# Two-layer image transformer: the first layer's reciprocal sums spread four heads per step on two halves of TensorE's rows

### Which function is being tuned?

```python
scores = jnp.einsum('bhqd,bhkd->bhqk', q, k) * scale + bias[None]
probs = jax.nn.softmax(scores, axis=-1)
y = jnp.einsum('bhqk,bhkd->bhqd', probs, v)
y = y.transpose(0, 2, 1, 3).reshape(bsz, seqlen, N_HEADS * HEAD_DIM)
return y @ wo.T
...
h = h + _L0_attn_ref(_layernorm(h, axis=-1), ...)
```

### Which lines change?

TensorE issues two spreads behind one another, each with 64 rows of `sumback` and of `rsum`: even pairs on rows 0 to 63, odd ones on rows 64 to 127. Before the next two it waits until both scales are done; the output products of the two pairs follow, each in a stretch of its own. The number of stretches, the other engines' programs, the tables and the weave stay as they are.

```diff
                 pe.wait_ge(rsum_ready.sem, rsum_ready.at(i, 1))
-                for j in range(8):
-                    if j >= 2:
-                        pe.wait_ge(y0_ready.sem, y0_ready.at(i, j - 1))
-                    mm(PS[:, j % 2, 0:T], sumback[:, j, :], rsum[:, :]).then_inc(rsum_wide.sem, 1)
-                    if j >= 1:
-                        yield
-                        pe.wait_ge(y0_ready.sem, y0_ready.at(i, j))
-                        for c in range(C):
-                            mm(PS[:, 2 + c, 0:T], wo0[:, j - 1, c * P:(c + 1) * P], y0[:, j - 1, :], j == 1,
-                               False, loose=True)
-                yield
-                pe.wait_ge(y0_ready.sem, y0_ready.at(i, 8))
-                for c in range(C):
-                    m = mm(PS[:, 2 + c, 0:T], wo0[:, 7, c * P:(c + 1) * P], y0[:, 7, :], False, True, loose=True)
+                def back(j):
+                    rows = slice(64 * (j % 2), 64 * (j % 2) + 64)
+                    mm(PS[:, j % 2, 0:T], sumback[rows, j, :], rsum[rows, :]).then_inc(rsum_wide.sem, 1)
+
+                def project(j):
+                    for c in range(C):
+                        m = mm(PS[:, 2 + c, 0:T], wo0[:, j, c * P:(c + 1) * P], y0[:, j, :], j == 0, j == 7,
+                               loose=True)
+                    return m
+
+                back(0)
+                back(1)
+                for j in range(0, 8, 2):
+                    yield
+                    pe.wait_ge(y0_ready.sem, y0_ready.at(i, j + 2))
+                    if j < 6:
+                        back(j + 2)
+                        back(j + 3)
+                    project(j)
+                    yield
+                    m = project(j + 1)
                 m.then_inc(wo0_done.sem, 1)
```

### What does the profiler show before the change?

One profiled execution on the slowest core, in us unless ns is written; L12 is line 12 of the kernel. 1 busy time (PEld: TensorE's weight loads), 2 busy tenths in 40 slices (PEclk: granted clock), 3 DMA queues, 4 the chain that ended last, 5 costly groups with the idle time before them and its releaser, 6 DMA issues.

```text
span 4757.1 us, 94785 instructions
## 1 busy us (share of the span) xinstructions
PE 4203.1 (88%) x35061; PEld 3164.4 (67%) x35061; DVE 2428.9 (51%) x7052; ACT 1891.5 (40%) x4097; POOL 753.0 (16%) x1764
## 2 busy tenths in 40 slices
PE   3799999999999999999999999999999999998737
PEld 2566776766667777666677677667776766676525
DVE  3355546545555555455555554555555545554452
ACT  1344433444444444344444344444444434443201
POOL 2111111111111111111111111111111111110000
PEclk8899999999899999899999999899999989999766
DMA  2000000000000000000000000000000000000000
GB/s 75 3 4 6 5 3 6 6 6 6 3 6 6 6 3 6 6 5 4 6 6 6 3 6 6 3 6 6 6 3 6 6 6 3 3 4 3 3 31 1
DMA packets 19608, 33.75 MB, mean 7 GB/s; under 512 B 3194, under 2 KB 12896, under 8 KB 18624
## 3 DMA queue, kind: packets, MB, share of 16 engines
q1 hardware_dynamic: 10816, 19.88, 1.3%
q10 hardware_dynamic: 8448, 8.42, 0.7%
HBM read 19.80 MB, written 8.50 MB: 6 GB/s over the span
## 4 chain that ended last, share of the span: by engine, by line
PE 74%; DVE 11%; ACT 7%; issue 7%; DMA 0%; SPq 0%; POOL 0%; ACTq 0%; DVEq 0%; POOLq 0%
PE PS L687 73%; ACT t_h L1213 2%; DVE t_mtok L1575 2%; DVE t_mtok L1675 1%; ACT t_qk L1228 1%; DVE t_qr L1656 1%; DVE t_qk L1567 1%; DVE t_sq L1654 1%; ACT t_qk L1227 1%; ACT t_att L1338 1%; ACT t_qkb L1244 1%; ACT t_att L1259 1%; DVE t_qr L1658 1%; ACT t_qkb L1240 0%; DVE t_h L1720 0%
## 5 line engine op out<-in xcount | busy, mean ns | idle before, releaser
L1259 ACT ACTIVATE t_att<-PS 86x470 f32<-86x470 f32 x512 | 280.4, 554 | 346.3 <-PE PS L687 341.3
L1575 DVE TENSOR_REDUCE t_mtok<-PS 86x2 f32<-86x172 f32 (+2 forms) x768 | 311.8, 467 | 116.0 <-PE PS L687 116.0
L1675 DVE TENSOR_REDUCE t_mtok<-PS 128x2 f32<-128x512 f32 x512 | 330.2, 687 | 46.2 <-PE PS L687 25.5
L687 PE MATMUL PS<-t_qr,t_km 64*128 64x256 f32 x2048 | 333.2, 416 | 18.6 <-ACT t_att L1338 17.5
L1338 ACT ACTIVATE t_att<-PS 128x1024 f32<-128x1024 f32 x256 | 261.5, 1021 | 216.8 <-PE PS L687 216.1
L687 PE MATMUL PS<-t_qkb 128*128 128x256 bf16 (+3 forms) x2560 | 322.3, 255 | 9.0 <-DVE t_mtok L1675 1.4
L619 POOL TENSOR_TENSOR t_sq<-t_sq 128x258 f32<-128x258 f32 x256 | 173.4, 677 | 943.7 <-ACT t_sq L1229 923.2
L1303 ACT ACTIVATE t_qkb<-t_qr,t_headmask 128x256 bf16<-128x256 f32 x512 | 249.9, 506 | 170.6 <-DVE t_mtok L1675 153.3
L687 PEld LDWEIGHTS PS<-t_qk 64*86 64x86 f32 x3072 | 237.0, 166 | 100.9 <-issue 71.4
L687 PE MATMUL PS<-t_qk 64*86 64x214 f32 (+2 forms) x3072 | 296.0, 330 | 0.9 <-DVE t_z L1534 0.9
L687 PEld LDWEIGHTS PS<-t_qkb 128*86 128x86 bf16 (+2 forms) x2560 | 219.5, 115 | 113.5 <-issue 17.4
(11 more groups left out here) (329 smaller groups left out, 8675.7 us busy)
## 6 DMA issues: line engine op xcount, KB each, us to landing
t_img<-in_x SPq DMA_DIRECT2D x32, 256.0 KB, 3.0
out_tokens<-t_osb ACTq DMA_DIRECT2D x32, 172.0 KB
out_tokens<-t_osb ACTq DMA_DIRECT2D x32, 85.0 KB
t_wq<-in_wq SPq DMA_DIRECT2D x1, 1024.0 KB
t_wo<-in_wo SPq DMA_DIRECT2D x1, 1024.0 KB
t_wq<-in_ew SPq DMA_DIRECT2D x1, 1024.0 KB, 6.9
t_wo<-in_ew SPq DMA_DIRECT2D x1, 1024.0 KB, 9.0
t_ew<-in_ew SPq DMA_DIRECT2D x1, 1024.0 KB, 12.0
```

Source lines behind the costliest of these rows:

```text
L687: return pe.matmul(o, l, r, start=start, stop=stop, skip_group_check=loose)
L1259: A(pr0[:, h % 6, :], PS[0:TT, h % 2, 0:W0], ACT.Exp).then_inc(probs0.sem, 1)
L1575: m = V.tensor_reduce(mtok[0:TT, t, 96 + 2 * j:98 + 2 * j], PS[0:TT, b:b + 2, kc:kc + kn], axis=AX_X, op=ALU.max)
L1675: V.tensor_reduce(mtok1[:, :, h:h + 1], PS[:, 4 + h % 2, :].rearrange("p (t n) -> p t n", t=2), axis=AX_X, op=ALU.max).then_inc(rowmax1.se ...
```

### How long did it take before?

| what | value |
|---|---|
| time, median of 3 runs | 4728.94 us (4723.85 to 4747.61) |
| profiled execution | 4758.95 us, its span 4757.1 us |
| TensorE busy | 4203.1 us, 88% of the span |
| VectorE busy | 2428.9 us, 51% |
| ScalarE busy | 1891.5 us, 40% |
| GpSimd busy | 753.0 us, 16% |
| chain that ended last | TensorE 74%, VectorE 11%, ScalarE 7% |
| mean granted TensorE clock | 0.934 of full speed |

### Faster or slower?

Run time went up by 5.3%.

The changed kernel takes 4998.64 us (median of 4 runs, 4984.5 to 5006.59), against 4738.19 us for the kernel before in the same comparison (4 runs, 4723.85 to 4747.61): the ratio is 1.0529, 95% interval 1.0489 to 1.057. It is 260 us slower. The other 19 us are there because the profiled execution of the kernel before (4758.95 us) was slower than each of its four timed runs, which left no trace.

What follows compares the result with a forecast made beforehand. TensorE was taken to set the pace. Losses of 4.5 us in three intervals and 1.5 in the first wait, less about 1 at the end, gave 5 us in each of 31 images, 155 us: 4880 us, range 4825 to 4925.

Steps and rivals of the forecast that it cites:

- the direction: Whole kernel: slower, given a chance of 0.89, against 0.06 for faster and 0.05 for within half a per cent.
- the wait for two scales: Every second step TensorE waits for two scales with row maxima between them, cutting its overlap with VectorE: 5.0 us against 3.5.
- The step between pairs: Per pair of steps, TensorE's products, VectorE's maxima and scales and about 0.1 us of handing over: 5.0 us against 3.5.
- The terms of VectorE (1.19 + 0.33 + 1.19 + 0.41): VectorE's share of a pair of steps, in us, for maxima, scale, maxima, scale.
- the pair of spreads: TensorE, per pair of steps: two 64-row spreads running at once, put at 0.5 us in the sum.
- the output product behind it: TensorE, per pair of steps: the output product following the spreads, put at 0.87 us.
- the rate inside a long run of products on half the rows: First layer's scores on the same halves: twelve records of 214 columns in 1.04 us, 0.09 each, against 0.22 for 257 columns.
- three intervals: Three intervals between pairs of steps in the stage, each 5.0 us against 3.5, lose 4.5 us.
- The first wait: The stage's first wait ends with the second scale, at 2033.4 instead of 2031.9: 1.5 us more.
- The saving by the halves: Two 64-row spreads run at once: a pair takes 0.43 to 0.65 us, not 0.87, saving 0.2 to 0.4, four times an image.
- The end of the stage: About 1 us comes back at the end, where TensorE waited for the last maxima anyway.
- little of it is absorbed: Of the 155 us added over 31 images, little is absorbed, since TensorE is 88% busy.

### Why the direction was right and the time was not

The forecast was 4880 us, 4825 to 4925, that is 155 us more; measured were 4998.64 us, 260 more. The direction and the mechanism of the wait were right; the sum was too small. Of the 105 us missed, about 20 are two terms of TensorE that were sized too low, about 40 the granted clock in the stage and 26 the granted clock outside it, both of which the forecast put at nothing. The last 19 lie between the profiled execution before and the faster timed runs that the 260 are taken from. "Stage" is here the time from the first spread of an image to the product of `t_qr` and `t_klast` that follows its last output product, and a "round" the time from one image's first spread to the next image's.

**Main cause: the wait for two scales, and it was foreseen.** In the new order TensorE waits until VectorE has scaled two head pairs before it issues the next spreads, output product and rough product; between these two scales VectorE has row maxima to take, and its next row maxima need that very rough product. The engines take turns where they overlapped. The trace has 125 such waits of 1.4 us, 175 us. With this order alone, and every spread on all 128 rows, the kernel still took 4987.26 us, a ratio of 1.0474 where the change has 1.0529. With the halves kept and the wait for the second scale put one stretch later the stage fell from 22.58 to 16.04 us, against 15.67 before; that kernel took 4862.71 us, still 1.0208 of before, because TensorE had more time at 1.2 GHz outside the stage, 17.0 us an image against 9.7.

**The step between pairs: 5.0 us forecast, 5.23 measured at full clock.** The terms of VectorE (1.19 + 0.33 + 1.19 + 0.41) came within 0.03. Mis-sized were two of TensorE's: the pair of spreads, forecast at 0.5 us, took 0.63, and the output product behind it, forecast at 0.87, took 0.97. The forecast had taken the rate inside a long run of products on half the rows, and no price for going into that form and out of it. So three intervals lose 5.2 us and not 4.5. The first wait, forecast at 1.5 us, cost about 1.3 by what is left of the sum. With the 0.9 that come back at the end the stage loses 21.2 - 15.55 = 5.65 us at full clock where 5.0 were forecast: 175 us in the 31 images that run beside another one, and not 155. That the waits themselves add up to 175 us as well is chance, as the stage has other gains and losses beside them.

**The saving by the halves: 0.2 to 0.4 us a pair forecast, 0.23 measured,** as the difference between the 5.23 us from pair to pair with halves and the 5.46 with all rows in the same order. Only pairs showed it: with the old order and single spreads on halves the kernel took 4842.8 us, 1.0165 of before, as each step grew from 1.74 to 2.05 us.

**The end of the stage: about 1 us back forecast, 0.9 measured.** From the second to last output product to the end of the stage it was 2.44 us after (2156.86 to 2159.30) and 3.32 before (2042.56 to 2045.88), with a wait for the finished row maxima in it (timeline of TensorE before):

```profile
2042.56 1.04 PE L687 MATMUL PS<-t_y,t_wo 128*128 128x257 f32 x4
2044.31 0.71 PE L687 MATMUL PS<-t_ident,t_mtok 128*128 128x128 f32 x4 [0.71 <-DVE t_mtok L1680]
2044.86 1.03 PE L687 MATMUL PS<-t_y,t_wo 128*128 128x257 f32 x4
2045.88 1.14 PE L687 MATMUL PS<-t_qr,t_klast 128*128 128x257 f32 x4
```

**The missing term: TensorE's clock.** The forecast stopped at "little of it is absorbed" and took every instruction at full clock, without a reason. In the stage the trace after has 3.6 us at 1.2 GHz for each image, before 0.4; with the low clock in it a pair took 6.68 us and not 5.23. That makes the mean stage 22.58 and not 21.2 us, about 40 us of the total. Why it falls there stays open. With the 1.39 us of waiting partly filled by products that nobody reads, the low clock left the stage (0.3 us an image), but it grew outside it, and the round as a whole had 18.3 us of it instead of 15.1. With all rows in every spread and the waits unfilled it left the stage too (0.1 us), and the round had 12.3. So neither the idling nor the half rows alone put it in the stage; whether the two together do is not shown.

**The last 26 us lie outside the stage and their cause stays open.** There an image takes 121.58 us against 120.70, and the difference goes with the time at the lower clock, 11.5 us against 9.7. With a single extra product per image on all rows, in the kernel before, it was 121.48, with four 120.50. Ten runs of the kernel before on one chip differ by 43 us, 1.4 us a round, so a difference of this size need not come from the change at all. With the wait put one stretch later it was 123.80, and why so much was not settled.

The three terms add up: 175 us from the stage at full clock, about 40 from the clock in the stage, 26 from the clock elsewhere, 241 between the two profiled executions.

### What carries over to other kernels?

When two engines hand work to each other in a fixed order, price a merged wait by what stands behind it: here it held back a rough product that the other engine needed, and the stage lost 5.6 us an image although a pair of spreads itself took 0.13 us less. Two half-row products save something only as neighbours, and the change of form has a price to be read from a lone one. Where TensorE is the bottleneck and idles in a new place, give the range room for its clock: 9 to 18 us a round were at 1.2 GHz in these traces, and outside the stage each such us cost about half a us.

### What did the runs show of the hardware?

A lone product of 64 rows among products of 128 rows took about 0.74 us, 0.63 to the next start and 0.10 more in the output product beside it, where one of 128 rows took 0.44; both have 257 columns in 32-bit floats. Two on different halves took the same 0.63 + 0.10 together. The Trainium skill has a rule for this on its page "TensorEngine Tiling (Array Packing)", section "Key Properties": changing the tiling mode, not just the tile, drains TensorE. The trace is in line with it: the 0.3 us appear where the form changes from 128 rows to 64 and back, once for a lone product and once for a pair.

The same kernel repeated on one chip had a mean granted clock between 0.931 and 0.941, with spans of 4771.9 and 4728.4 us, so the time of this kernel moves with its clock by nearly one per cent; an effect below that is better read from the stage's length in the trace than from the time alone.
